# A graph attention layer with residual and row norm: four target tiles' plain sums in the first block, another order of the last block

**Profiler page.** One profiled execution on the slowest core, in us unless ns is written; L12 is line 12 of the kernel. 1 busy time (PEld: TensorE's weight loads), 2 busy tenths in 40 slices (PEclk: granted clock), 3 DMA queues, 4 the chain that ended last, 5 costly groups with the idle time before them and its releaser, 6 DMA issues. The chain is left out here.

```text
span 998.3 us, 12975 instructions
## 1 busy us (share of the span) xinstructions
PE 956.2 (96%) x4356; PEld 787.7 (79%) x4356; DVE 669.7 (67%) x1249; ACT 440.8 (44%) x799; POOL 115.0 (12%) x352
## 2 busy tenths in 40 slices
PE   7898979999999999999999999999999999999993
PEld 4676658888888888788888888888888888888872
DVE  6878856668668576476585685767675675666664
ACT  4555544344355354254444444443543443544421
POOL 0000000012012102102101110120120120011113
PEclk9899979999999999999999999999999999999997
DMA  6465553333334234234244343433433332333301
GB/s 202 157 198 161 132 143 106 94 107 111 101 101 123 83 104 134 70 103 135 70 111 116 101 115 93 121 96 105 118 100 100 106 111 83 96 102 106 106 6 42
DMA packets 129570, 109.00 MB, mean 109 GB/s; under 512 B 10336, under 2 KB 100320, under 8 KB 129504
## 3 DMA queue, kind: packets, MB, share of 16 engines
q1 hardware_dynamic: 128640, 106.74, 37.8%
q10 hardware_dynamic: 864, 1.44, 0.5%
HBM read 101.32 MB, written 6.83 MB: 108 GB/s over the span
## 5 line engine op out<-in xcount | busy, mean ns | idle before, releaser
L513 PE MATMUL bank<-e_hi,x_hi 128*128 128x512 f32 (+1 forms) x728 | 275.9, 379 | 5.6 <-DVE e_lo L674 5.4
L530 PE MATMUL bank<-x_hi,adj_r 128*128 128x512 f32 x676 | 268.5, 397 | 10.9 <-DVE x_lo L639 10.8
L515 PE MATMUL bank<-e_lo,x_hi 128*128 128x512 f32 (+1 forms) x728 | 274.7, 377 | 0.0
L514 PE MATMUL bank<-e_hi,x_lo 128*128 128x512 f32 (+1 forms) x728 | 274.4, 377 | 0.0
L531 PE MATMUL bank<-x_lo,adj_r 128*128 128x512 f32 x676 | 264.8, 392 | 0.0
L337 ACT ACTIVATE e_hi<-u,c_col 128x512 fp32r<-128x512 f32 (+1 forms) x182 | 125.9, 692 | 242.6 <-DVE u L662 118.4
L674 DVE SCALAR_TENSOR_TENSOR e_lo<-u,c_col,e_hi 128x512 fp32r<-128x512 f32 (+1 forms) x182 | 129.9, 714 | 56.8 <-ACT e_hi L337 47.2
L344 ACT CAST adj_r<-raw 128x512 fp32r<-128x512 f32 (+1 forms) x182 | 105.6, 581 | 139.8 <-PE bank L531 114.7
L513 PEld LDWEIGHTS bank<-e_hi,x_hi 128*128 128x128 f32 x728 | 138.1, 190 | 35.1 <-DVE e_lo L674 9.7
L530 PEld LDWEIGHTS bank<-x_hi,adj_r 128*128 128x128 f32 x676 | 127.8, 189 | 40.1 <-DVE x_lo L639 13.4
L514 PEld LDWEIGHTS bank<-e_hi,x_lo 128*128 128x128 f32 x728 | 138.1, 190 | 25.3
(11 more groups left out here) (101 smaller groups left out, 722.5 us busy)
## 6 DMA issues: line engine op xcount, KB each, us to landing
raw<-adj_t_dram SPq DMA_DIRECT2D x156, 256.0 KB, 2.9
adj<-adj_t_dram SPq DMA_DIRECT2D x156, 256.0 KB, 2.9
out_dram<-y SPq DMA_DIRECT2D x26, 256.0 KB, 3.2
z1s<-x_dram SPq DMA_DIRECT2D x14, 256.0 KB, 3.4
raw<-adj_t_dram SPq DMA_DIRECT2D x26, 128.0 KB, 2.4
adj<-adj_t_dram SPq DMA_DIRECT2D x26, 128.0 KB, 2.2
z2s<-x_dram SPq DMA_DIRECT2D x6, 256.0 KB, 5.0
y<-x_dram SPq DMA_DIRECT2D x6, 256.0 KB, 3.8
```

The source lines that it names most:

```text
L513: nc.tensor.matmul(z1[k][:, 0:n], x_hi[:, j, kk], e_hi[s][:, 0:n], start=(j == 0), stop=False)
L514: nc.tensor.matmul(z1[k][:, 0:n], x_lo[:, j, kk], e_hi[s][:, 0:n], start=False, stop=False)
L515: ins = nc.tensor.matmul(z1[k][:, 0:n], x_hi[:, j, kk], e_lo[s][:, 0:n], start=False, stop=(j == TILES - 1))
L530: nc.tensor.matmul(z2[t % 2][:, :], adj_r[s][:, k, :], x_hi[:, j, :], start=(j == 0), stop=False)
```

**Starting point.**

| | us |
|---|---|
| runs shown, median of 3 (lowest to highest) | 999.09 (998.92 to 999.33) |
| the profiled execution, its own time | 1000.1 |
| its span, first to last instruction | 998.3 |
| TensorE busy | 956.2 |
| VectorE, ScalarE, GpSimd busy | 669.7, 440.8, 115.0 |
| mean granted TensorE clock, share of full speed | 0.982 |

**Task.**

```python
attn_a = sigmoid(concat([adj @ x, x], 1) @ Wa.T + ba)
attn_b = sigmoid(concat([adj @ x, x], 1) @ Wb.T + bb)
h = x @ W_sa
scores = (h @ a_sa[0, :512])[:, None] + (h @ a_sa[0, 512:])[None, :]
e = where(adj != 0, exp(-leaky_relu(scores, 0.01)), 0)
attn = e / (e.sum(1, keepdims=True) + 1e-5)
x_a = attn @ h
x_b = adj @ (x @ W_gcnb) + b_gcnb
out = layernorm(x + sigmoid(attn_a * x_a + attn_b * x_b))
```

**Change tried.**

1. **The first block's plain sums.** Four target tiles (0 to 3) in place of two. `sum_first(j)` takes one source tile for all four targets: eight matmuls into banks 6, 7, 4 and 5. Its adjacency comes as one load of the four tiles' blocks `adj_t[0:4, :, j, :]` (lines of 512 bytes). Five source tiles go ahead of the first step (AHEAD = 5), the other 21 one after each step but those after steps 6, 12 and 18 (REST) and the last two. The banks that `sum_v` and `spread_l` use change with that.
2. **Queues of the first block.** VectorE does one whole piece and two rights ahead of its first mask, and the others between steps; the pieces of the weight matrices go in twos at the end. SyncE loads `raw` for every source tile; `l_rows` of block 1 is saved at step 7 in place of 22. `steep` of a block's first step stands behind `weights_hi` of the last step of the block before (in all blocks); `sum_e(0)` goes one step later.
3. **Phases 0 and 1** have no plain sums; the phases 2 to 22 make the plain sum of `t + 2` as before. Phase 23 makes only the first four chunks of tile 25's (LAST_FIRST = 4).
4. **The last block** has its 26 steps in the phases 20, 21 and 22 (9, 9 and 8) and none in 23. The last z1 is copied out in phase 23.
5. **The end.** TensorE: tile 24's transposes wait for the low part of tile 23's, then chunk 4 of tile 25, tile 23's z2 projection, tile 24's projections, chunks 5 and 6, tile 25's. Tile 25's z2 projection goes in two halves of 256 columns into two banks, and its last operations (add, tanh, residual, statistics) go by halves. The tiles 24 and 25 have own buffers for `y` (in z1s) and for `x + 0.5`. Their norm runs on VectorE, with one power on GpSimd. Each is stored in two halves.

```diff
     QUARTERS = [list(range(0, 7)), list(range(7, 13)), list(range(13, 20)), list(range(20, 26))]
+    LAST_QUARTERS = [list(range(0, 9)), list(range(9, 18)), list(range(18, 26)), []]
+    AHEAD = 5
+    REST = (6, 12, 18)
...
+                    if t + 2 == LAST:
+                        c = [i] if i < LAST_FIRST else []
+                    yield b, q, t, i, (steps[i] if i < len(steps) else None), (c if t + 2 >= WIDE else [])
...
+        def first_bank(n):
+            return bank[(6, 7, 4, 5)[n]]
...
 @block.sync
             def load_raw(m):
+                if m > LAST_CHUNK:
                     return
                 since(sp, adj_r_ready, m - RAW_RING + 1)
+                if m < TILES:
+                    source = adj_t[0:WIDE, :, m, :].rearrange("t p i -> p t i")
...
             load_piece(0)
             load_raw(0)
             load_piece(1)
+            load_raw(1)
             load_piece(2)
             load_piece(3)
-            load_raw(1)
+            load_raw(2)
             load_adj(0)
             load_piece(4)
+            load_raw(3)
             load_adj(1)
             load_piece(5)
+            load_raw(4)
             load_piece(6)
             load_adj(2)
+            load_raw(5)
             load_piece(7)
-            load_raw(2)
...
 @block.scalar
             for j in range(TILES):
                 if j + 1 < TILES:
                     source_factor(j + 1)
-                steep(j + 1)
+                    steep(j + 1)
                 weights_hi(j)
+                pieces_hi(j)
+                if FIRST_AFTER[j] is not None:
+                    adjacency(FIRST_AFTER[j])
                 if j == TILES - 2:
                     load_l(1)
                     row_factor(0)
             copy_z2(0)
+            copy_z2(1)
+            steep(TILES)
...
+                    if t == LAST - 2:
+                        act.wait_ge(e_used, STEPS)
+                        for k in range(KT):
+                            nc.scalar.copy(last_z1(k)[0], z1[k][:, 0:2 * P]).then_inc(z1_hi_ready, 1)
...
 @block.tensor
+            def sum_first(j):
+                s = j % ADJ_R_RING
+                pe.wait_ge(adj_r_ready, j + 1)
+                pe.wait_ge(lo_ready, j + 1)
+                for n in range(WIDE):
+                    nc.tensor.matmul(first_bank(n)[:, :], adj_r[s][:, n, :], x_hi[:, j, :], start=(j == 0), stop=False)
+                    ins = nc.tensor.matmul(first_bank(n)[:, :], adj_r[s][:, n, :], x_lo[:, j, :], start=False,
+                                           stop=(j == TILES - 1))
+                ins.then_inc(adj_r_used, 1)
...
             sum_v()
-            sum_z2(0)
+            sum_first(0)
+            sum_first(1)
             spread_l()
-            for m in range(1, 4):
-                sum_z2(m)
+            for j in range(2, AHEAD):
+                sum_first(j)
             for j in range(TILES):
-                if j == TILES - 2:
+                if j == TILES - 1:
                     sum_e(0)
                 sum_z1(j)
-                if j % 2 == 0 and 4 <= j // 2 + 2 < 2 * CHUNKS:
-                    sum_z2(j // 2 + 2)
+                if FIRST_AFTER[j] is not None:
+                    sum_first(FIRST_AFTER[j])
...
+            pe.wait_ge(zt_lo_ready, 2 * (LAST - 1))
+            turn(LAST - 1, turned)
+            sum_z2(chunk_number(LAST, LAST_FIRST))
             project_z2(LAST - 2)
+            pe.wait_ge(z1_lo_ready, KT)
+            project_last_z1(LAST - 1, bank[0])
+            pe.wait_ge(zt_lo_ready, 2 * LAST - 1)
+            project(1, zt, zt_rest, bank[2])
+            for c in range(LAST_FIRST + 1, CHUNKS):
+                sum_z2(chunk_number(LAST, c))
+            project_last_z1(LAST, bank[1], range(0, 2))
             pe.wait_ge(denoms, BLOCKS)
-            turn(LAST - 1, turned)
             turn(LAST, z2[0])
-            pe.wait_ge(u_ready, LAST - 1)
+            project_last_z1(LAST, bank[1], range(2, KT))
+            pe.wait_ge(zt_lo_ready, 2 * LAST)
+            pe.wait_ge(p1_scaled, LAST)
+            for n, half in enumerate(HALVES):
+                project(1, lambda k: e_hi[2][:, k * P:(k + 1) * P], lambda k: e_lo[2][:, k * P:(k + 1) * P], last_p2[n],
+                        half=half)
...
 @block.vector
+            def spread(t, st, number):
+                n = t - LAST + 1
+                m = last_m[n]
+                dve.wait_ge(stats_ready, number)
+                nc.vector.bn_aggr(m[:, 0:2], st).then_inc(last_steps[n], 1)
+                dve.wait_ge(last_steps[n], 1)
+                nc.vector.tensor_scalar(m[:, 2:3], m[:, 1:2], EPS_NORM, None, ALU.add).then_inc(last_steps[n], 1)
...
-            for j in range(WIDE):
-                right(j)
-            for i in range(WIDE, LOOK):
-                source(i)
+            right(0)
+            piece_lo(WIDE)
+            right(1)
```

More of the change, by code:

```diff
@@ L340, in adjacency @@
             def adjacency(m):
-                n = chunk(chunk_of(m)[1])[1]
+                n = parts(m)
                 act.wait_ge(raw_loaded[m % RAW_RING], 16 * (m // RAW_RING + 1))
@@ L435, in _ @@
                     row_factor(0)
-            for i in range(TILES + LOOK, PIECES):
-                piece_hi(i)
             copy_z2(0)
-            for b, q, t in phases():
-                for i, j in enumerate(QUARTERS[q]):
+            copy_z2(1)
+            steep(TILES)
+            for b, q, t, i, j, chunks in places():
+                if j is not None:
                     g = b * TILES + j
-                    steep(g + 1)
+                    if j < TILES - 1:
+                        steep(g + 1)
                     if j == TILES - 2 and b < LASTB:
@@ L606, in _ @@
-            project_z2(LAST - 2)
+            for b, q, t, i, j, chunks in places():
+                if i == 0:
+                    since(pe, zt_lo_ready, 2 * t)
+                    turn(t, turned)
+                    if q == 0 and b > 1:
+                        pe.wait_ge(denoms, b)
+                for c in chunks:
+                    sum_z2(chunk_number(t + 2, c))
+                if j == TILES - 2 and b < LASTB:
+                    sum_e(b)
+                if j is not None:
+                    sum_z1(b * TILES + j)
+                if i == 1 and t >= 1:
+                    project_z2(t - 1)
+                if i == 3 and t == LAST - 2:
+                    sum_e(LASTB)
+                if i == 4:
+                    project_z1(t)
```

434 lines of the change are left out of this document (254 added, 180 removed).

**Effect.** The kernel now needs 3.8% less time.

The changed kernel takes **961.3 us** (median of 4 runs, 960.17 to 962.28) where the kernel before took 999.21 beside it: ratio 0.962, 95% interval 0.9604 to 0.9637. The forecast was 961.0, range 955 to 972.

A forecast was written before the change was run, and what follows sets the result against it. TensorE bounds the middle; the first block loses 35 us to waiting and slow clock. Savings of 8.9 (first block), 21.1 (phases 0 and 1) and 8.1 (end, including 0.4 before it) sum to 38.1: 961.0 us, range 955 to 972.

The forecast's parts named there:

- the 0.7 booked for SyncE's queue: First block: loads queued behind waits on earlier casts were expected to cost 0.7 us, between 0 and 9.
- it just fits: First block: first weights ready near 22, while the lead of 40 matmuls and `spread_l` lasts to 22.2.
- B: First block's head starves: SyncE's queue behind the casts leaves the lead short and the clock falls; 970 us, chance 0.13.
- F: First block is fed at VectorE's old pace and the 104 matmuls only lengthen it; 993 us, chance 0.02.
- G: First block: the clock drops with the PSUM bank changes, all 520 matmuls at 0.427; 1065 us, slower, chance 0.02.
- removes the wait: First block's end: the new hand-over removes the wait that left TensorE idle from 121 to 141.59; counted within the 8.9.
- booked stall of 2.5: Phase 0: one parcel of VectorE's gate work may show, taken as 2.5 us, bounds 0 and 6.3.
- starts with a lead: Phase 1: TensorE's work is the same as in phase 0 and it starts with a lead, so no stall booked.
- rival C: Phases 0 and 1 are fed by VectorE: 3.8 us more, plus 3 to 4 of slow matmuls; 968 us, chance 0.10.
- the booked waits of 2.2 and 1.2: The end: TensorE waits 2.2 us for tile 23's scaling, high and low part, and 1.2 for tile 25's low part.
- Rival D: The end: VectorE's queue is later than counted, 5 us less gain; 966 us, chance 0.08.
- Rival E: No gaps at all: 2.5, 0.7 and 1.4 us better than forecast; 956 us, chance 0.06.

The follow-up runs named there:

- x3_two_targets: The changed kernel with the plain sums of target tiles 2 and 3 cut to their first source tile; one run, 962.96 us (kernel before on this chip 1006.53).
- x9_run_save: Kernel before with the new hand-over, the 2 KB of left terms saved as 128 runs of 16 bytes instead of 512 single numbers; 990.65 us, ratio 0.9859.
- x1_boundary: Kernel before with only the new hand-over: left terms saved at source tile 7, block 1's first exponential behind the first block's last weights; 1006.13 us, ratio 0.9998.
- x11_save_mid: Changed kernel with four orders altered, no work added, and block 1's left terms saved at source tile 14 instead of 7; 955.68 us, ratio 0.9504.

**Why the prediction was right.**

**First block**, forecast 8.9, measured 9.3. The count of matmuls at full pace gave 132.0 and TensorE needed 132.30; the 0.7 booked for SyncE's queue was not lost in this trace. The cover "it just fits" is right to 0.2 us: the first low part ended at 22.32 and the first weighted sum began at 22.42. Rivals B, F and G fall by the first three rows of the stretches. G was the one with a rule beside it: with `sum_first` cycling four further banks the granted clock stays 1.00 for 120 us. The Trainium skill ("TensorE: Matmul & The Clock Gate", section "A second HAM failure mode: psum-queue depth-cycling") ties that drop to small idle gaps; the trace has the bank changes without gaps, and no drop.

That the profiled execution lost nothing here was partly luck: in the five later traces with this first block TensorE stops for 0.84 to 1.44 behind the save of left terms, and block 1 begins at 133.77 to 134.46, up to 1.8 later than forecast. The prediction priced the loads and not that save. And the 9.3 is a balance that it did not draw up: by x3_two_targets the new queues and the hand-over alone begin block 1 15.7 sooner, and the second pair of target tiles gives 6.4 of that back.

One sentence of this part was off, though not its sum: that the new hand-over "removes the wait". By the runs it does not gain by itself as it is written (0.9998); it moves the save's cost to source tile 7, and the two extra target tiles' plain sums are what hides most of it there (a wait of 4.47 at 65.58 in x3_two_targets, none in the changed kernel's trace). Without the hand-over the fill loses 4.4 at block 1's begin. I had priced the two as one without saying so; with the save in runs of 16 bytes the hand-over gains 6.8 without any fill. The 512-byte lines priced at nothing by the earlier trace rows were rightly so: up to 127 us the 28 loads of `raw`, 26 of them with such lines, landed in 3.7 (median), where the 14 with longer lines up to 141 us had taken 3.6 before.

**Phases 0 and 1**, forecast 21.1, measured 20.2. The booked stall of 2.5 was to be in phase 0 alone, since phase 1 "starts with a lead". It was 1.12 and 0.33 in phase 0 and 1.50 at the end of phase 1, where phase 2's transposes wait for tile 1's low part: 2.95. Thinner dot products take 3.3 away, so VectorE is the cause. It is rival C's cause at a small part of its price: 0.45 more than booked, where C had 3.8, and the granted clock stayed at 1.00, where C had 3 to 4 us of slow matmuls. The sum came near although a place was wrong. The lead was there, but it covered the wrong thing: phase 1's first weights were ready 3.35 before TensorE took them (the low part ended at 153.77, its first matmul began at 157.12), and no weights were late in that phase. What came late was tile 1's own low part (ready at 180.62 on VectorE): its high part stands in ScalarE's queue behind weights that had waited 1.91 for VectorE's mask. The prediction had no wait for it.

**The middle**, 0.65 measured for 0.4. "At the other boundaries little was idle, so nothing is booked" was right for the pair (3.2 lost at block ends before, 2.7 after), but by chance: in other traces the later block ends lose from nothing (x9_run_save) to 12 us (x1_boundary), with the same late save. The sign "no idle until tile 23's last projection" did not hold for that reason (1.74 and 0.50 at two block ends).

**The end**, 7.7 forecast, 7.8 measured, with the booked waits of 2.2 and 1.2 at 1.98 and 1.30 and the last matmul 7.2 ahead of the span's end for 7.5 (it was 17.0 ahead of it before). The wait of 2.2 should have been 2.1 by its own rows (961.85 + 0.69 - 960.45). Rival D falls. The 4.83 for the store did go, but not by the own buffers: without them 0.45 comes back, so it was mostly the order of the end. Rival E, no gaps, was priced at 956; x11_save_mid, which has hardly any, took 955.68, on a chip where the kernel before took 1002.89, and part of what it gained was at block ends that E did not count.

**The sum.** The parts came out 0.4 better, 0.9 worse, 0.25 better and 0.1 better than forecast, so the hit on the total (961.3 for 961.0) is in part a cancelling of misses.

**What to carry to other kernels.**

When one engine bounds most of a kernel, count its instructions at the pace of a busy stretch, look for stretches where it idles or its clock is low, and move work there that needs nothing late; then check at the receiving end that the engine which had been hidden (here VectorE in phases 0 and 1) still is. Here a transfer of 512 pieces of 4 bytes held up the loads beside it far beyond its own bytes: give such a transfer a time at which the bounding engine has work in hand, issue it early enough that nobody waits, and try longer pieces. An order whose side effect eats its gain looks worthless when it is tried by itself, so look where the gain went, and undo one part of the whole as well as trying the part.

**What was not expected of the hardware.**

The same 2 KB took 10.5 us to land in 512 pieces (x1_boundary) and 3.4 in 128 (x9_run_save), and in the first case the loads of 256 KB issued from 4 us before it to 8 us behind it took 8.2 us (`adj`, median of four) instead of 3.2. Why a save just ahead of a block's end costs nothing in one place and up to 5.5 us in another, from one run and one chip to the next, was not settled; that it is the save was shown by moving it.
